# Cross-attention and a quantised layer on one core: weight pieces moved to other units, their loads ahead of block copies, and the mask laid out by blocks

### What does this kernel compute?

```
h = layernorm(x)
q = rope(h @ wq)            # 32 heads of 128
k = rope(ctx @ wk)          # 8 heads, each used by 4 query heads
v = ctx @ wv                # 8 heads
p = softmax(q @ k.T / sqrt(128) + mask)     # 256 x 256 for each head and batch
x = x + (p @ v) @ wo
w = lut4 picked by 4 bit planes of qweight (lut8 by 8 for rows with |h| > 64)
out = x + layernorm(x) @ w.T + bias
```

### What was edited?

Five edits. The pieces of wo are split in units 0, 1, 3 and 4 of a round (before: 1, 2, 3, 4), those of wq in 8, 9, 12 and 13 (before: 8, 10, 12, 14). Where a piece's load stands in its own unit (u % 4 == 3), it is issued ahead of that unit's block copies. In every fourth unit (u % 4 == 3) VectorE writes the output's low part ahead of the mask operation, in the other odd units behind it. The mask arrives from the host with its columns laid out by blocks, and the mask operation walks in the order of blocks: it reads the scores in PSUM with a stride of 4 elements, and reads the mask and writes in straight runs of 64; before, it read both straight and wrote strided. TensorE's own transpose of unit 1 no longer waits for a low part.

```diff
-            PIECE[g * UNITS + 1 + h] = ("wo", g, h)
+            PIECE[g * UNITS + (0, 1, 3, 4)[h]] = ("wo", g, h)
         for h in range(REP if g + 1 < ROUNDS else 0):
-            PIECE[g * UNITS + 8 + 2 * h] = ("wq", g + 1, h)
+            PIECE[g * UNITS + (8, 9, 12, 13)[h]] = ("wq", g + 1, h)
...
                 if u % REP == REP - 1 and u + 1 < NU:
                     load_keys(u + 1)
                     load_mask(u + 1)
+                if u % REP == REP - 1 and u in PIECE:
+                    load_weights(u)
                 if u % 2 and u not in PE_TURNS:
                     move_blocks(u)
...
                 if u % 2 == 0 and u not in PE_TURNS:
                     move_blocks(u)
-                if u % REP == REP - 1 and u in PIECE:
-                    load_weights(u)
                 if u % REP != REP - 2 and u + 1 in PIECE:
-                    if u in ROW_AT:
-                        sp.wait_ge(row_step, 4 * ROW_AT[u] + 4)
+                    if u + 1 in ROW_AT:
+                        sp.wait_ge(row_step, 4 * ROW_AT[u + 1] + 4)
                     if u - 1 in SIDE:
                         sp.wait_ge(x_stored, 4 * 16 * (SIDE[u - 1][0] + 1))
                     load_weights(u + 1)
...
                 pe.wait_ge(p_ready, u + 1)
-                pe.wait_ge(pT_lo, u + 1)
                 if u > 1:
+                    pe.wait_ge(pT_lo, u + 1)
                     pe.wait_ge(x_lo, 2 * NT)
...
-            def by_keys(u, row):
-                return row if u in PE_TURNS else row.rearrange("p (m b) -> p m b", b=P // QUAD)
+            def by_blocks(row):
+                return row.rearrange("p (m b) -> p b m", b=P // QUAD)
...
                     last = dve.tensor_tensor_reduce(
-                        out=probs[:, u % 2, t, :] if u in PE_TURNS else prob_blocks[:, u % 2, t],
-                        in0=by_keys(u, s_ps[:, t * S:(t + 1) * S]),
-                        in1=by_keys(u, mask_t[:, t, :]), scale=1.0, scalar=-3.0e38, op0=ALU.add, op1=ALU.max,
+                        out=by_blocks(probs[:, u % 2, t, :]) if u in PE_TURNS else prob_part(u, t),
+                        in0=by_blocks(s_ps[:, t * S:(t + 1) * S]),
+                        in1=mask_t[:, t, :].rearrange("p (b m) -> p b m", b=P // QUAD), scale=1.0, scalar=-3.0e38, op0=ALU.add, op1=ALU.max,
                         accum_out=row_max[:, u % 2, t:t + 1])
...
+                if u >= LAG and u % REP == REP - 1:
+                    output_low(u - LAG)
                 if u < NU - 1:
                     add_mask(u)
-                if u >= LAG and u % 2:
+                if u >= LAG and u % REP == 1:
                     output_low(u - LAG)
...
+    arrays["mask_BxSxS2_ff0"] = np.ascontiguousarray(
+        arrays["mask_BxSxS2_ff0"].reshape(nb, s, s // 4, 4).transpose(0, 1, 3, 2)).reshape(nb, s, s)
```

More of the change, by code:

```diff
@@ L219, in build_xattn_ffn @@
         prob_rows = prob_t[:, :].rearrange("p (s n) -> p s n", s=2)
-        prob_blocks = prob_t[:, :].rearrange("p (s b t m) -> p s t m b", s=2, b=P // QUAD, t=TS)
         prob_parts = prob_t[:, :].rearrange("p (s b t m) -> p s t b m", s=2, b=P // QUAD, t=TS)
```

### What did one profiled run look like?

How to read it: one execution, slowest core, us unless ns; L and a number is a source line. 1 busy time by engine, 2 the same in 40 slices (tenths; PEclk the granted TensorE clock), 3 DMA queues, 4 the chain that set the end, 5 groups by cost and what they waited for, 6 DMA issues and landing times.

```text
span 2552.9 us, 35038 instructions
## 1 busy us (share of the span) xinstructions
PE 2403.4 (94%) x11982; PEld 2018.1 (79%) x11982; DVE 1731.7 (68%) x3810; ACT 1150.3 (45%) x2475; POOL 499.5 (20%) x674
## 2 busy tenths in 40 slices
PE   9999999989898989898989899999989898989999
PEld 8989987778777878787878777877878787877887
DVE  8887875767676767666767676666667676766454
ACT  5555544455454545454544444444444444444110
POOL 1000002222122222221222222222222222221211
PEclk9999999999999999999999999999999999999999
DMA  6565575434333333433357433333333333334321
GB/s 248 164 217 187 184 248 187 139 101 114 98 111 105 103 109 99 115 106 105 110 160 243 156 101 91 102 92 100 87 98 95 95 95 91 101 85 144 121 75 50
DMA packets 323185, 321.44 MB, mean 126 GB/s; under 512 B 31680, under 2 KB 259264, under 8 KB 323008
## 3 DMA queue, kind: packets, MB, share of 16 engines
q1 hardware_dynamic: 323008, 319.20, 41.6%
HBM read 181.73 MB, written 71.30 MB: 99 GB/s over the span
## 4 chain that ended last, share of the span: by engine, by line
PE 56%; DVE 17%; DMA 7%; ACT 6%; issue 5%; SPq 5%; POOL 4%; ACTq 0%; DVEq 0%
PE bank L863 13%; PE bank L785 13%; PE bank L901 7%; PE bank L724 6%; PE bank L747 6%; PE bank L835 5%; DVE probs L1653 4%; SPq L591 4%; DVE residual L1695 4%; PE bank L801 4%; DMA raw<-in_L_xattn_wo 4%; POOL probs L1808 3%; ACT probs L1178 3%; DVE weights_split L1380 2%; DVE probs L1669 2%
## 5 line engine op out<-in xcount | busy, mean ns | idle before, releaser
L863 PE MATMUL bank<-weights_split,small_split 128*128 128x512 f32 x3072 | 747.9, 392 | 39.2 <-DVE small_split L1679 19.7
L785 PE MATMUL bank<-acts_split,weights_split 128*128 128x512 f32 (+1 forms) x3168 | 753.4, 387 | 0.0
L863 PEld LDWEIGHTS bank<-weights_split,small_split 128*128 128x128 f32 x3072 | 570.3, 188 | 178.3 <-DVE small_split L1679 37.1
L785 PEld LDWEIGHTS bank<-acts_split,weights_split 128*128 128x128 f32 x3168 | 573.9, 191 | 104.7 <-DMA acts_split<-x_scratch 0.3
L1808 POOL TENSOR_SCALAR probs<-probs,row_numbers 128x256 f32<-128x256 f32 x512 | 286.8, 573 | 1467.6 <-DVE row_numbers L1665 1467.6
L1178 ACT ACTIVATE probs<-probs,row_numbers 128x256 f32<-128x256 f32 x512 | 256.4, 501 | 434.9 <-DVE row_numbers L1660 434.9
L1653 DVE CUSTOM_DVE_ANT_0 probs<-bank,mask_tile 128x256 f32<-128x256 f32 x512 | 274.6, 611 | 85.7 <-PE bank L801 84.9
L835 PE MATMUL bank<-small_split 128*128 128x512 f32 x762 | 223.4, 433 | 96.0 <-DVE small_split L1674 85.2
L1669 DVE STREAM_TRANSPOSE probs<-probs 128x512 f32<-128x512 f32 x252 | 179.4, 712 | 175.7 <-POOL probs L1808 175.7
L835 PEld LDWEIGHTS bank<-small_split 128*128 128x128 f32 x762 | 151.8, 204 | 145.6 <-DVE small_split L1674 93.3
L801 PEld LDWEIGHTS bank<-small_split 128*128 128x128 f32 x1536 | 226.4, 197 | 27.8 <-DMA small_split<-k_scratch 3.4
(11 more groups left out here) (120 smaller groups left out, 2150.2 us busy)
## 6 DMA issues: line engine op xcount, KB each, us to landing
small_split<-probs SPq DMA_DIRECT2D x1008, 64.0 KB, 2.1
raw<-in_L_xattn_wq SPq DMA_DIRECT2D x61, 512.0 KB, 3.6
raw<-in_L_xattn_wo SPq DMA_DIRECT2D x60, 512.0 KB, 3.4
k_scratch<-small_split SPq DMA_DIRECT2D x64, 256.0 KB, 2.3
v_scratch<-small_split SPq DMA_DIRECT2D x32, 512.0 KB, 2.9
x_scratch<-raw SPq DMA_DIRECT2D x64, 256.0 KB, 2.8
acts_split<-x_scratch SPq DMA_DIRECT2D x32, 512.0 KB, 5.7
mask_tile<-in_mask_BxSxS_ff SPq DMA_DIRECT2D x64, 256.0 KB, 3.1
```

The source lines that it names most:

```text
L785: last = pe.matmul(query_bank(j)[:, 0:wide], wq_s[:, h, c, a, :], xT[:, c, m, b * S:b * S + wide], start=c == 0 and i == 0, stop=c == C - ...
L863: last = pe.matmul(out_ps[part][:, :], o_s[:, a, u % 2 * S + t * P:u % 2 * S + (t + 1) * P], wo_s[:, h, m, n * BANK:(n + 1) * BANK], start ...
```

### How long did it take before?

| | before |
|---|---|
| median time | 2556.27 us |
| profiled execution, its own time | 2554.64 us |
| its span | 2552.9 us |
| granted TensorE clock, mean | 0.979 |
| TensorE matmul (PE) busy | 2403.4 us (94%) |
| VectorE (DVE) busy | 1731.7 us (68%) |
| ScalarE (ACT) busy | 1150.3 us (45%) |
| GpSimd (POOL) busy | 499.5 us (20%) |
| mask operation on VectorE, L1653 | 512 times, 611 ns each |
| chain that ended last | PE 56%, DVE 17%, DMA 7%, ACT 6% |

### What was predicted before the run?

TensorE was taken to set the pace in the attention part, its idle time being what can be won. Terms: 2556 - 78 (stall) - 19 (projection wait) - 10 (smaller waits) + 6 (new waits) = 2455 us, range 2435 to 2482.

### Faster or slower?

New time over old: 0.954, so faster.

The changed kernel takes 2437.5 us, the median of 4 runs (2435.98 to 2447.07), against 2556.94 us for the kernel before: ratio 0.954, 95% interval 0.9513 to 0.9566, 119 us less. The profiled execution took 2438.7 us, with a span of 2436.9 us.

A forecast was written before the change was run, and what follows sets the result against it.

The forecast's parts named there:

- The main cause: SyncE's queue, unit 3: third output weight piece's load issued behind four block copies, making attend matmuls start 5.95 us late.
- the large term: Attend matmuls, fifteen rounds: early load, with the piece before split in unit 1, removes the wait; 75 to 80 us.
- idle time is all that can be won: TensorE: what can be won is its idle time, 150 us in the whole span.
- The term for the new units: Pieces avoid units 2, 6, 10 and 14, with their projection adds: 19 us, and about 5 us before attend matmuls.
- The 1.24 us before the projection of unit 3: TensorE wait blamed on unit 2's weight split behind four projection adds on VectorE, delaying the mask; 15 x 1.24 = 19 us.
- The term for the low part: VectorE: low part written ahead of the mask takes perhaps 5 us of the short waits for it.
- Off TensorE's path: VectorE's mask laid out by blocks: operation from 0.61 towards 0.41 us, easing VectorE but not on TensorE's path.
- The allowance of 6 us for new waits: New short waits from splits in neighbouring units sharing one raw buffer: 5 to 10 us, entered as 6.
- The way to the other side: Strided PSUM read slows mask, odd-unit splits put VectorE behind: 0.6 us in each of 256 units, 2610 us; slower 0.04.

### Why was the prediction right, and where its steps missed?

**Direction and size.** Forecast was 2455 us, with 2435 to 2482 as range, faster with 0.94. Measured were 2437.5 us, inside the range but only 2.5 us above its lower end, and 17 us below the point. The direction and the main mechanism were right; that the number came this near is in part luck, as the terms below show.

**The main cause held.** The prediction said that one load per round, the wo piece of unit 3, stood behind four block copies in SyncE's queue, and that the stall behind it was the large term. With only that load moved ahead in the kernel before, the time fell from 2555.54 to 2455.32 us; with only that load put back in the changed kernel, it rose from 2437.5 to 2531.57 us. So 94 to 100 of the 119 us are the load's place in the queue. The copies wait in SyncE's queue until VectorE has transposed the blocks of unit 3, and then take 2.49 us to issue; a load that needs neither stood behind both. In the kernel before it went out at 1535.67 us, right behind the copies of 1533.13, and after at 1469.03, ahead of those of 1471.61. The Trainium skill, DMA: Bandwidth & Descriptors, section Anatomy of one DMA — SWDGE (gpsimd) path, says that any semaphore wait of a DMA happens on the issuing sequencer, before dispatch; these rows, with SyncE as the issuer, agree.

**The large term was mis-sized, and the clock was missing from it.** It was put at 78 us of idle time, for the early load together with the piece before it moved to unit 1, and the wait was to disappear. The early load alone took 66 us from the idle time before the attend matmuls (96.0 to 30.1 us); in the full change it was 54 us (to 41.9), and 1.51 us of the wait were left in the round shown. The prediction also held that idle time is all that can be won, and so left out the clock: with each of the fifteen stalls, of 5.2 to 6.6 us, the six attend matmuls behind it took 2.92 or 2.93 us and not 1.6 to 1.7, the granted clock was 0.65 and 0.50 behind the two that were looked at, and TensorE's busy time for the same matmuls was 2403.4 us before and 2376.2 us with the early load alone. A sign of these 27 us was in the trace beforehand (2.93 us for six attend matmuls), and they were in no term. That the piece before had to be split in unit 1 for it was wrong: the early load alone left it in unit 2.

**The term for the new units failed.** The 1.24 us before the projection of unit 3, 19 us in all, and 5 us more were to go because the splits leave the units with the four projection adds. Put back into their old units, the pieces cost nothing: 2437.91 us against 2437.5. The 1.24 us were gone there too. They stand with the early load alone (1.23 us), are 0.95 us with the mask by blocks as well, and leave the projection once the low part is written ahead of the mask, in the old units: 0.81 us then stand before the query matmuls of the same unit. So this term counted a wait that another edit moved away. What the new units do take is 13.6 us from the waits of all query matmuls (16.6 to 3.0), and 14.2 us come up before the attend matmuls (27.7 to 41.9). The new units with the low part behind the mask were not tried.

**The term for the low part failed too.** It was to bring 5 us. The waits before the projections did fall, 21.9 to 5.9 us with the old units, but the mask and the rotation of the query, which stand behind it on VectorE, came that much later, and the query matmuls waited 16.6 us instead of 0.1. The ratios to the kernel before were 0.9515 without and 0.9547 with it, intervals overlapping. With the plain mask, the new units, this order and the dropped wait of unit 1 together even cost 17 us (2472.38 against 2455.32 us).

**The mask layout was put off the path, and it is the second cause.** Its duration was forecast well, 0.61 towards 0.41 us, measured 0.421. But it was given no us in the sum. With the plain layout back in the changed kernel the time was 2472.38 us, 35 us more; added to the early load in the old order, together with the dropped wait of unit 1, it won 0.0096 of the time before, 24.5 us, of which the dropped wait's share is some 3.6 us. "Off TensorE's path" was a misreading: the page of the kernel before gives the mask operation 4% of the chain that ended last. What VectorE does behind each mask is what ends many of TensorE's waits (with the plain layout the rotated query alone ended 16.0 us of them, before the query matmuls), so two operations that are 0.19 us shorter in each of 256 units show in part. That they show only once the long stall is gone is not shown: the four other edits together were worth 24 us while the stall stood, and 18 us behind the early load (0.9611 to 0.954).

**The sum came near by errors that cancel.** Too much was given to the stall's idle time, the units and the low part; nothing to the clock (27 us), the mask (21 to 35 us) and the dropped wait of unit 1 (TensorE's idle time there was 5.0 us before and 0.0 after). The allowance of 6 us for new waits from splits that share the one staging buffer was in the right direction: 14 us more stood before the attend matmuls with the new units. They go with an earlier load: with it issued one unit earlier, ahead of the copies of unit 2, the idle time before the attend matmuls fell from 41.9 to 20.5 us, the wait in unit 4 of a round from 1.51 to 0.18 us, and the ratio from 0.954 to 0.9458.

**The way to the other side**, a loss to 2610 us, needed the mask operation's strided read of PSUM to be slower than the strided write it replaced. It was not: 0.421 us, about as fast as the straight form's 0.41.

**Open.** Why the attend matmuls wait longer with the new units when the load stands where the change put it wasn't taken apart, and the dropped wait of unit 1 wasn't tried alone; its few us are read from the idle time of one group.

### What carries over to other kernels?

In a queue that issues in order, look at what each transfer stands behind: one load of a staging buffer behind copies that wait for a late engine cost 94 to 100 us here, though the two engines it held up, ScalarE and VectorE, were busy for 45% and 68% of the span. When a stall of several us goes, add what the clock gives back behind it, read from the same matmuls in an undisturbed unit. Look in the chain that ended last before you call an operation off the path: the mask operation had 4% of it and was worth 21 to 35 us. Two changes of order only moved waits from one group of matmuls to another, so add up the idle time of all groups before you count one as won, and don't count one wait for two edits.

### What did the runs show of the hardware beyond the forecast?

- The granted clock falls within and behind a single wait of TensorE. In the stall of 5.95 us it was 0.67 in the mean, 0.65 in the 4.2 us behind it and 1.00 in the 10 us after that; in the earlier round 0.90 in the stall of 5.4 us, 0.50 (1.2 GHz) for 4.3 us and 0.93 in the next 10 us. The six attend matmuls took 2.92 or 2.93 us there; behind the 1.51 us wait of the changed kernel they took 1.70 us at 1.00.
- The length of the wait alone doesn't say whether the clock falls. Behind one wait of 2.55 us in the changed kernel the granted clock was 0.55 and the six attend matmuls took 2.73 us; behind one of 3.14 us, in the changed kernel with its pieces in the old units and the low part behind the mask, it was 1.00 and they took 1.69 us:

```profile
1246.16 2.73 PE L834 MATMUL bank<-small_split 128*128 128x512 f32 x6 [2.55 <-DVE small_split L1673]
1246.10:1249.00 2.90, 2.84 (x8) 2.26 (x9) 1.91 (x3) 1.10 (x2) 0.35 (x1) 0.55 0.74 274
...
901.80 1.69 PE L834 MATMUL bank<-small_split 128*128 128x512 f32 x6 [3.14 <-DVE small_split L1673]
901.70:904.60 2.90, 2.80 (x15) 2.42 (x16) 2.11 (x4) 1.54 (x2) 0.39 (x1) 1.00 0.00 0
```

- For the mask operation of VectorE (256 float32 in each of 128 partitions) a write to SBUF that jumps 512 bytes from element to element costs 611 ns, and with a straight write a read from PSUM that jumps 16 bytes costs 421 ns, about as much as straight operands (400 to 420 ns). It doesn't take a jump of 512 bytes: in the four units that TensorE transposes, the changed kernel writes with a jump of 16 bytes and reads as in its other units, and takes 0.60 to 0.63 us:

```profile
2233.11 0.60 DVE L1652 CUSTOM_DVE_ANT_0 probs<-bank,mask_tile 128x256 f32<-128x256 f32 x1
```

The Trainium skill, SBUF — State Buffer, section Door 1: The DMA port swizzle (why `[64,N]` ≈ `[32,N]`), gives SBUF lines of 16 bytes with a penalty for each access that crosses to a new line, which fits both slow writes. It gives PSUM lines of 8 bytes, where any pattern with gaps slows matmuls; for this read by VectorE the runs show no price.
